# Splitting a token's two expert rows into a lower and an upper one, and normalising layer 2's attention on GpSimd

### Which function is being tuned?

```python
# layer 2, attention
scores = einsum('bqhd,bkhd->bhqk', q, k) / TEMP
attn = softmax(scores, axis=-1)
out = einsum('bhqk,bkhd->bqhd', attn, v).reshape(b, sq, 1024) @ Wo + bo + residual
# layers 1 to 3, experts (in layer 3 an expert takes at most 640 rows)
idx = top_k(router(x), 2)
y = shared(x) + sum over the two experts e of weight[e] * expert_e(x)
```

### Which lines change?

The lower of a token's two rows is now first in the index, and the upper second. All lower rows are scattered before the upper ones, and the index is handed over before the gates are worked out. In layer 3 the first loads wait for the lower rows' scatters alone. Lower rows are gathered when all but the last 1, 1 and 3 tiles are stored, upper rows after the last. Tiles of layers 1 and 2 run H first, and units fill from the other end. The shared part is added to X beside the last four tiles. In layer 2's attention GpSimd multiplies a head's probabilities by its reciprocal sums ahead of their transposes, which lag three heads in place of two.

```diff
-T_LAG2 = 2
+T_LAG2 = 3
-TILES = {1: "FFH" * 7 + "FH", 2: "FFFH" * 5, 3: "FFH" * 8}
+TILES = {1: "HFF" * 7 + "HF", 2: "HFFF" * 5, 3: "FFH" * 8}
+LAST = {1: 1, 2: 1, 3: 3}
+PAIRS = TT // 2
...
         def ptrans_pe(pe, layer, b, k):
-            pe.wait_ge(s.p, b * NH + k + 1 + PS)
+            pe.wait_ge(s.pn, b * NH + k + 1)
...
+        def recip2_dve(dve, b, k):
+            s = att[2]
+            b, k = b + k // NH, k % NH
+            dve.wait_ge(s.p, b * NH + k + 1 + PS)
+            dve.reciprocal(rrec[:, :, k:k + 1], rsums(b, k, 1)).then_inc(s.rr, 1)
+        def pnorm2_pool(pool, b, k):
+            s = att[2]
+            b, k = b + k // NH, k % NH
+            pool.wait_ge(s.rr, b * NH + k + 1)
+            x = Srow[:, k % RS, :, :]
+            pool.tensor_tensor(x, x, rrec[:, :, k:k + 1].broadcast_to([P, TPB, SEQ]), ALU.mult).then_inc(s.pn, 1)
-        def spread2_pe(pe, b, g):
-        def widen2_act(act, b, g):
-        def spread2_act(act, b, g):
...
         def onorm2_dve(dve, b, g):
             dve.wait_ge(s.av, b * QUAD + g + 3)
-            dve.wait_ge(spread2_out, b * QUAD + g + 1)
-            dve.tensor_tensor(OT2[:, 2 * g:2 * g + 2, :], psum[:, 4, :].rearrange("p (c t) -> p c t", c=DC),
-                              Rsb2[:, :, :], ALU.mult).then_inc(s.on, 1)
+            dve.tensor_copy(OT2[:, 2 * g:2 * g + 2, :], psum[:, 4, :].rearrange("p (c t) -> p c t", c=DC)
+                            ).then_inc(s.on, 1)
...
         def att2_step_dve(dve, b, r, k, cur, prev, nxt):
             if cur:
                 max_dve(dve, 2, b, k)
+            if cur if k else prev:
+                recip2_dve(dve, b, k - 1)
...
         def routing_dve(dve, layer, n):
+            link(dve.tensor_tensor(t0, rows_, msk, ALU.mult))
+            link(dve.tensor_reduce(tok_f[:, 1, :], t0, AX.X, ALU.max))
+            link(dve.tensor_scalar(t1, msk, -4.0 * SKIP, 4.0 * SKIP, ALU.mult, ALU.add))
+            link(dve.tensor_tensor(t0, t0, t1, ALU.add))
+            link(dve.tensor_reduce(tok_f[:, 0, :], t0, AX.X, ALU.min))
+            link(dve.tensor_copy(s_idx[:, :, :], tok_f[:, 0:2, :]))
+            dve.sem_inc(moe.idx, 1)
...
         def moe_sp(sp, layer):
             def body(i, j, more):
                 if more:
+                    if layer == 3 and j == 1:
+                        sp.wait_ge(moe.sh, 16 * TT)
                     load(i, j + 2)
...
-            sp.wait_ge(moe.sc, 16 * TOPK * TT * layer)
+            sp.wait_ge(moe.sc, 16 * TOPK * TT * layer - (16 * TT if layer == 3 else 0))
...
         def moe_pool(pool, layer):
-            for t in range(TT):
-                for k in range(TOPK):
+            for k in range(TOPK):
+                for t in range(TT):
                     pool.indirect_dma_start(xrows[:, :], ...
+                                            ).then_inc(moe.sh if layer == 3 and k else moe.sc, 16)
+            pool.wait_ge(moe.idx, 2 * layer)
+            for q in range(2 * PAIRS):
+                k = q // PAIRS
+                if q % PAIRS == 0:
+                    stored = nt if k else nt - LAST[layer]
+                    for s in range(2):
+                        pool.wait_ge(moe.ys[s], 16 * (p_base(layer, s) + (stored + 1 - s) // 2) + 16)
+                if q >= 4:
+                    pool.wait_ge(moe.cb, 2 * TT * (layer - 1) + 2 * (q - 4) + 2)
+                upto = rows if k else P * UNIT[layer][nt - LAST[layer]]
+                for h in range(2):
+                    t = 2 * (q % PAIRS) + h
+                    pool.indirect_dma_start(YG[:, q % 4, h, :], None, yrows[0:upto, :],
+                                            bass.IndirectOffsetOnAxis(g_idx[:, k, t:t + 1], 0)).then_inc(moe.g[q % 4], 16)
...
         def moe_dve(dve, layer):
             def body(i, j, more):
+                last = isinstance(i, int) and i * per + j - (NT[layer] - 4)
+                if SHARED[layer] and isinstance(i, int) and last >= 0:
+                    xadd_dve_(dve, ACC, 4 + layer, 4, last, shared_in)
+                    if last == 3:
+                        dve.wait_ge(shared_in, 4 * layer)
                 if not gated:
+                    if not more:
+                        for q in range(4):
+                            combine_pair(dve, layer, q)
                     dve.wait_ge(moe.down, i * per + (tb + j + 1))
...
-            combine_dve(dve, layer)
+            combine_dve(dve, layer, 0 if ffn_shape(layer)[2] else 4)
```

More of the change, by code:

```diff
@@ L86, in first_unit @@
         else:
-            units.append(2 * full if kind == "F" else 2 * FULLS[layer] + half)
+            units.append(HALVES[layer] + 2 * full if kind == "F" else half)
         full, half = full + (kind == "F"), half + (kind == "H")
@@ L92 @@
 UNIT = {n: first_unit(n) for n in TILES}
+LAST = {1: 1, 2: 1, 3: 3}
+for _n in TILES:
+    assert UNIT[_n][NT[_n] - LAST[_n]] == max(UNIT[_n][w] for w in range(NT[_n] + 1 - LAST[_n]))
+PAIRS = TT // 2
 WROW = {1: 2 * DC * 704 + F1 * D, 2: DC * 1024 + F2 * D + F2 + D, 3: DC * 1024 + F3 * D}
@@ L248, in __init__ @@
                 if n == 2:
-                    s.pt, s.rx, s.on = sem("a2_pcopy"), sem("a2_widened"), sem("a2_onorm")
+                    s.pt, s.pn, s.on = sem("a2_pcopy"), sem("a2_pnorm"), sem("a2_ocopy")
                     return
@@ L283, in __init__ @@
             def __init__(s):
-                s.idx, s.sc, s.tr, s.xt, s.up, s.act, s.hid, s.down, s.y, s.cb = (
-                    sem(f"moe_{w}") for w in ("index", "scattered", "trans", "tcopy", "up", "act", "hid",
+                s.idx, s.sc, s.sh, s.tr, s.xt, s.up, s.act, s.hid, s.down, s.y, s.cb = (
+                    sem(f"moe_{w}") for w in ("index", "scattered", "scattered_high", "trans", "tcopy", "up", "act", "hid",
                                               "down", "y", "combined"))
@@ L613, in exp_act @@
                 acc = rsum[:, b, qt, k:k + 1] if isinstance(b, int) else rsum[:, bass.ds(b, 1), qt, k:k + 1]
-                ins = act.activation(Pb[:, k % PS, qt, :], psum[:, k % 2, qt * SEQ:(qt + 1) * SEQ], ACT.Exp,
+                ins = act.activation(Srow[:, k % RS, qt, :], psum[:, k % 2, qt * SEQ:(qt + 1) * SEQ], ACT.Exp,
                                      bias=nmax[:, k % PS, qt:qt + 1], scale=1.0, accum_out=acc)
@@ L624, in ptrans_pe @@
                     mm = pe.transpose(psum[:, 2 + k % 2, kt * SEQ + qt * P:kt * SEQ + (qt + 1) * P],
-                                      Pb[:, k % PS, qt, kt * P:(kt + 1) * P], ident[:, :])
+                                      Srow[:, k % RS, qt, kt * P:(kt + 1) * P], ident[:, :])
             mm.then_inc(s.t, 1)
@@ L632, in pcopy_dve @@
             s = att[layer]
-            dve.wait_ge(s.t, b * NH + k + 1 + PS)
+            dve.wait_ge(s.t, b * NH + k + 1 + RS)
             dve.wait_ge(s.av, b * QUAD + k // QUAD + 1)
@@ L1084, in stage2_pool, with att2_step_pool @@
             pool.tensor_copy(CTb[:, :, :], CT[:, :, bs(b)]).then_inc(staged2, 1)
+        def att2_step_pool(pool, b, r, k, cur, prev, nxt):
+            if nxt and k == 0:
+                stage2_pool(pool, b + 1)
+            if cur if k else prev:
+                pnorm2_pool(pool, b, k - 1)
         def att2_pool(pool):
             stage2_pool(pool, 0)
-            with pool.Fori(1, BATCH) as b:
-                stage2_pool(pool, b)
+            att2_loop(pool, att2_step_pool)
         def scores2_pe(pe, b, r, k):
@@ L1119, in pv2_pe @@
             mm.then_inc(s.av, 1)
-        def recip2_dve(dve, b, g):
+        def recip2_dve(dve, b, k):
             s = att[2]
-            dve.wait_ge(s.p, b * NH + QUAD * (g + 1) + PS)
-            dve.reciprocal(rrec[:, :, QUAD * g:QUAD * (g + 1)], rsums(b, QUAD * g, QUAD)).then_inc(s.rr, 1)
-        def spread2_pe(pe, b, g):
+            b, k = b + k // NH, k % NH
+            dve.wait_ge(s.p, b * NH + k + 1 + PS)
+            dve.reciprocal(rrec[:, :, k:k + 1], rsums(b, k, 1)).then_inc(s.rr, 1)
+        def pnorm2_pool(pool, b, k):
             s = att[2]
[L1128 to L1137, removed]
-        def widen2_act(act, b, g):
[L1140 to L1145, removed]
-        def spread2_act(act, b, g):
-            act.wait_ge(spread2, b * QUAD + g + 1)
-            act.activation(Rsb2[:, :, :], psum[:, 7, :].rearrange("p (c t) -> p c t", c=DC), ACT.Copy
-                           ).then_inc(spread2_out, 1)
+            b, k = b + k // NH, k % NH
+            pool.wait_ge(s.rr, b * NH + k + 1)
+            x = Srow[:, k % RS, :, :]
+            pool.tensor_tensor(x, x, rrec[:, :, k:k + 1].broadcast_to([P, TPB, SEQ]), ALU.mult).then_inc(s.pn, 1)
         def onorm2_dve(dve, b, g):
@@ L1165, in wo2_pe @@
                 pe.wait_ge(s.on, nb * QUAD + 2)
-                pe.wait_ge(spread2_out, nb * QUAD)
+                if not (isinstance(nb, int) and nb == 1):
+                    pe.wait_ge(wo2_out, nb * 1 - 1)
             for m in range(8):
@@ L1238, in build @@
         Y2_SQRT = 11
```

(136 more changed lines are left out.)

7 lines of the change are left out of this document (removed).

### Where does the old version spend its time?

The page is one execution under the profiler, slowest core; times in us unless marked ns, Lnnn a source line. Parts: engine busy times, 40 slices in busy tenths (PEclk is TensorE's granted clock), DMA queues, the critical chain, the costliest instruction groups (busy, mean ns, idle before and its releaser), DMA issues.

```text
span 2674.8 us, 39304 instructions
## 1 busy us (share of the span) xinstructions
PE 2245.8 (84%) x12662; PEld 1639.8 (61%) x12662; DVE 1076.6 (40%) x3428; ACT 949.5 (35%) x2257; POOL 577.1 (22%) x797
## 2 busy tenths in 40 slices
PE   3997688799999939998998699999996599819992
PEld 2664365556787826666665566678883266608982
DVE  5787466411222254545445521111005567512222
ACT  2885366111111114444444221222222277502220
POOL 2862484220000040000000040000006077140004
PEclk7998799799999969999999699999998899859996
DMA  6780674212665540000000211046652277112223
GB/s 141 126 174 18 99 131 59 96 39 99 203 204 183 181 143 1 1 1 1 0 1 1 83 67 38 0 138 230 208 183 73 40 124 115 54 66 91 98 91 104
DMA packets 135354, 247.65 MB, mean 93 GB/s; under 512 B 14800, under 2 KB 114684, under 8 KB 125760
## 3 DMA queue, kind: packets, MB, share of 16 engines
q1 hardware_dynamic: 126016, 221.42, 31.8%
q0 software_dynamic: 9216, 24.72, 2.9%
HBM read 192.94 MB, written 53.61 MB: 92 GB/s over the span
## 4 chain that ended last, share of the span: by engine, by line
PE 67%; DVE 7%; issue 6%; DMA 6%; POOL 6%; ACT 5%; SPq 1%; DVEq 0%; POOLq 0%; ACTq 0%
PE psum L1852 16%; PE psum L1865 11%; PE psum L1596 7%; PE psum L1610 6%; PE psum L1056 3%; PE psum L1101 3%; DMA arena<-yrows,Srow 2%; PE psum L1168 2%; PE psum L592 2%; PE psum L1116 2%; DMA arena<-parts 2%; PE psum L902 2%; PE psum L1049 2%; PE psum L652 2%; PE psum L624 2%
## 5 line engine op out<-in xcount | busy, mean ns | idle before, releaser
L1852 PE MATMUL psum<-arena 128*128 128x256 f32 (+1 forms) x2328 | 446.8, 350 | 3.0 <-DVE arena L1915 2.7
L1852 PEld LDWEIGHTS psum<-arena 128*128 128x128 f32 x2328 | 385.3, 191 | 60.1 <-issue 10.9
L1816 POOL DMA_INDIRECT arena<-yrows,Srow x96 | 93.1, 969 | 1067.0 <-DMA yrows<-arena 1038.7
L1865 PE MATMUL psum<-arena 128*128 128x256 f32 x1336 | 309.9, 383 | 0.0
L552 DVE CUSTOM_DVE_ANT_0 Srow<-psum,biasL 128x256 f32<-128x256 f32 (+1 forms) x640 | 221.9, 393 | 129.5 <-PE psum L535 125.9
L1865 PEld LDWEIGHTS psum<-arena 128*128 128x128 f32 x1336 | 244.1, 190 | 46.0 <-issue 17.7
L1927 DVE TENSOR_TENSOR arena<-arena,psum 128x256 f32<-128x256 f32 (+1 forms) x234 | 87.9, 376 | 413.6 <-ACT arena L1901 413.6
L605 ACT ACTIVATE PTb<-psum 128x512 f32<-128x512 f32 (+1 forms) x384 | 213.2, 560 | 97.7 <-PE psum L592 95.0
L592 PE MATMUL psum<-ident,Srow 128*128 128x128 f32 x1408 | 224.5, 279 | 3.3 <-ACT PTb L605 2.1
L535 PE MATMUL psum<-arena 96*128 96x256 bf16 (+1 forms) x768 | 148.2, 278 | 77.2 <-DMA arena<-parts 74.1
L579 ACT ACTIVATE Srow<-Srow,nmax 128x256 f32<-128x256 f32 (+1 forms) x384 | 165.8, 483 | 83.9 <-DVE nmax L552 83.9
(11 more groups left out here) (279 smaller groups left out, 3080.6 us busy)
## 6 DMA issues: line engine op xcount, KB each, us to landing
arena<-parts SPq DMA_DIRECT2D x288, 128.0 KB, 6.1
arena<-in_f1r SPq DMA_DIRECT2D x23, 1408.0 KB, 6.3
arena<-in_f2r SPq DMA_DIRECT2D x20, 1156.0 KB, 5.7
arena<-in_f2r SPq DMA_DIRECT2D x20, 1024.0 KB, 5.0
arena<-in_f1r SPq DMA_DIRECT2D x23, 768.0 KB, 4.9
parts<-HT SPq DMA_DIRECT2D x32, 384.0 KB, 3.1
arena<-xrows SPq DMA_DIRECT2D x46, 256.0 KB, 4.6
yrows<-arena SPq DMA_DIRECT2D x46, 256.0 KB, 2.2
```

Of the source, the lines that this page charges most:

```text
L1816: pool.indirect_dma_start(YG[:, t % 4, k, :], None, yrows[0:rows, :], bass.IndirectOffsetOnAxis(g_idx[:, k, t:t + 1], 0)).then_inc(moe.g[t ...
L1852: mm = pe.matmul(psum[0:w, bank + bk, 0:tok], wv[:, kc, k * P:k * P + w], XT[:, s, kc, 0:tok], start=(kc == 0), stop=(kc == DC - 1))
L1865: mm = pe.matmul(psum[:, 4 + s, t * D:(t + 1) * D], hidT[0:w, k, t * P:(t + 1) * P], d[0:w, k, :], start=(k == 0), stop=(k == nf - 1))
```

### How long did it take before?

| what | before |
|---|---|
| median of 3 runs | 2670.09 us (2662.97 to 2672.68) |
| the profiled execution, its span | 2676.58 us, 2674.8 us |
| busy: PE, DVE, ACT, POOL | 84%, 40%, 35%, 22% |
| a batch of layer 2's attention (1147.62 to 1208.42): PE, DVE, ACT, POOL busy | 60.80 us: 54.99, 31.25, 29.29, 0.61 |
| layer 3's GpSimd product of 128x512 (L569) | 1064 ns |
| first gather of layers 1, 2, 3 | at 947.88, 2017.37, 2626.53 us |
| layer 1, an F tile on PE: up, down | 8.83 us, 5.77 us |
| layer 2, an F tile on PE: up, down | 6.91 us, 6.91 us |

### What happened to the run time?

Run time went down by 3.0%.

The changed kernel takes 2588.74 us (median of 4 runs, 2585.70 to 2595.08) beside 2671.39 us of the kernel before: a ratio of 0.9697, 95% interval 0.9679 to 0.9715. Run again with the experiments it took 2593.08 us, ratio 0.9704 (0.9687 to 0.9721). It is faster by 77 to 83 us, where 82 were forecast.

What follows compares the result with a forecast made beforehand. TensorE was taken to bound layer 2's attention (55.0 of a batch's 60.8 us), and all four gains to lie on the path. 24 + 24 + 41 - 3 = 86 us, 2670 - 86 = 2584, said as 2588 us, between 2560 and 2622.

Steps and rivals of the forecast that it cites:

- The attention: Layer 2's attention: removed transposes and widening steps, GpSimd's product on an almost idle engine; 3 us for eight batches, 24 us.
- small stalls: Whole kernel: allowance that moved the forecast from the summed 2584 us to 2588 us.
- The ends of the expert layers: Layers 1 to 3: early lower-row gathers hide 14 us each in layers 1 and 2, 13 in layer 3; 41 us.
- The front of layer 3: Layer 3's start: 16 scatters leave the path, 20.4 us, and gates behind the index save some 3.5; sum 24 us.
- Layer 1's routing: Layer 1: VectorE's longer tail of routing delays the shared expert by about 3 us.
- up to 3.9 us: Layer 2's attention: most a batch could gain without transposes and waiting before them; 3 counted, the longer lag's drain taken off.
- The other side: Reciprocal blocking VectorE's queue adds 1 us to each of 128 heads, uneven tiles starve on weights: 2690 us; slower 0.03.

### Why was the prediction right, and where one term was off?

The main cause is the 32 indirect DMAs of each expert layer, which GpSimd sends out one after the other while TensorE has no expert work: half of them now overlap with expert tiles. With the lower rows gathered only after all stores the kernel took 2635.04 us in place of 2593.08, so the early gathers are worth 42.0 us; with layer 3's loads held for the upper rows' scatters it took 2611.59 us, so starting on the lower rows alone is worth 18.5 us. Layer 2's attention adds 15.4 us (2608.51 us with the old one). With all three undone the kernel took 2669.27 us, 0.9994 of the time before: what else is in the change nets nothing measurable.

The forecast of 2588 us beside 2588.74 is closer than its terms deserve. The attention fell 8.6 us short of its 24; 4 us had been allowed for small stalls, and the kernel's second median, 2593.08 us, is 5 us above the forecast.

- **The ends of the expert layers: right.** The forecast was 14, 14 and 13 us. The traces show 15.8, 14.5 and 12.8, and gathering the lower rows only after all stores cost 42.0 us together, where 41 were forecast. The step that carried it was to ask not when gathers may start but when the ring has room: four pairs fit, and the next need VectorE, whose last products come before TensorE's last ones. In layer 3 GpSimd waits 14.00 us on the full ring, and the upper rows start 10.3 us after the last product's end in place of 3.0: 7.3 us of 20 stay on the path, where 7 were forecast.
- **The front of layer 3: right.** Forecast 24 us, of which 20.4 for 16 scatters 1.28 us apart and 3.5 for gates moved behind the index. The trace shows 23.5 us; holding the first loads for the upper rows' scatters too brought 20.24 us of TensorE's waiting back, which leaves some 3.3 us for the gates.
- **Layer 1's routing: right in size.** VectorE's operations behind the index delay the shared expert by 2.5 us; 3 were forecast.
- **The attention: right that the transposes were worth removing, too large in size, and one cost left out.** The forecast was 3 us for each of eight batches, 24 us. A middle batch fell from 60.8 us to between 58.1 and 59.1 where the clock held, and the part alone was worth 15.4 us. The term that was mis-sized is "up to 3.9 us" a batch, the 2.45 us of busy time of the transposes' own group and 1.45 us of waiting before them, of which 3 were counted. The step that failed is that GpSimd's product, put on an almost idle engine, was priced at nothing for the others. A group's busy time holds what overlaps with the neighbouring matmuls in the pipeline: TensorE's own fell by only 2.02 us a batch. And of the 1.5 us of waiting 1.1 came back at other places: the scores' wait for the exponential grew from 3.4 to 4.1 us a batch, and 0.4 us of waiting for VectorE's copy is new. TensorE's timeline shows where, in a pair of heads with no other matrices to fill it, first before the change, then after (L1101 and L1109 are the scores, L1135 the transposes that went, L1124 the product with V):

```profile
1184.28 1.13 PE L1101 MATMUL psum<-arena 64*128 64x256 f32 x8 [0.68 <-ACT Srow L614]
...
1188.31 0.60 PE L1135 MATMUL psum<-ident,arena 128*128 128x128 f32 x4
1189.99 1.14 PE L1101 MATMUL psum<-arena 64*128 64x256 f32 x8 [1.09 <-ACT Srow L614]
```
```profile
1161.28 1.14 PE L1109 MATMUL psum<-arena 64*128 64x256 f32 x8 [0.74 <-ACT Srow L617]
...
1163.87 1.95 PE L1124 MATMUL psum<-PTb,ACC 128*64 128x256 f32 x16 [0.43 <-DVE PTb L639]
1167.54 1.14 PE L1109 MATMUL psum<-arena 64*128 64x256 f32 x8 [1.73 <-ACT Srow L617]
```

From scores to scores the pair takes 6.26 us after and 5.71 before, although four transposes went: here the chain of scores, maximum and exponential sets the pace, and a transpose taken out becomes waiting. The chain itself grew too. The next scores wait for the exponential of the pair's second head, this waits for the head's maximum, and the maximum stands in VectorE's queue behind two sums of two tiles. Timelines of VectorE and GpSimd in the same pair, before and then after (L544 and L547 are the maximum, L1227 and L1219 the sums):

```profile
1185.46 0.69 DVE L544 TENSOR_REDUCE nmax<-psum 128x2 f32<-128x512 f32 x1 [1.07 <-PE psum L1101]
...
1186.67 0.68 DVE L1227 TENSOR_TENSOR xtmp<-xtmp,biasL 128x512 f32<-128x512 f32 x1
...
1188.11 0.68 DVE L544 TENSOR_REDUCE nmax<-psum 128x2 f32<-128x512 f32 x1
```
```profile
1162.46 0.69 DVE L547 TENSOR_REDUCE nmax<-psum 128x2 f32<-128x512 f32 x1 [0.71 <-PE psum L1109]
...
1163.31 1.04 POOL L1142 TENSOR_TENSOR Srow<-Srow,rrec 128x512 f32<-128x512 f32 x1 [2.03 <-DVE rrec L1134]
...
1163.73 1.17 DVE L1219 TENSOR_TENSOR xtmp<-xtmp,biasL 128x512 f32<-128x512 f32 x1
...
1165.66 0.68 DVE L547 TENSOR_REDUCE nmax<-psum 128x2 f32<-128x512 f32 x1
```

Beside GpSimd's product the first sum takes 1.17 us in place of 0.68. With it, and 0.07 us that the new reciprocal puts ahead of the copy, the second maximum starts 3.20 us after the first in place of 2.65: the 0.55 us by which the pair grew. The pair comes six times in the attention; it took 5.61 to 5.81 us in each trace with the old attention and 6.16 to 6.36 in each with the new one as it stands. With the reciprocal put behind the copy, GpSimd's product started later and met the second sum instead: that one took 1.30 us, and the pair of this batch 6.38. So the 2.4 us of a batch are 2.1 us at the group of transposes that had the wait before it, 0.44 us at each of two groups where TensorE was the limit, and 0.55 us lost at the fourth.

- **The other side did not come.** The fear was that VectorE's queue, blocked by each head's reciprocal, would add 1 us a head. With the reciprocal put behind the copy the kernel took 2604.69 us, 11.6 us more, so the reciprocal ahead of it is not what holds the queue. What GpSimd's product cost in VectorE's queue on the path is the 0.55 us a batch, not 1 us a head. The 2690 us of that side do not follow from its terms either: 1 us for each of 128 heads on top of 2584 would be 2712. Nor did the turned tile order starve on weights, since with the three parts undone but that order kept the time was that of before.

### What carries over to other kernels?

Where one engine sends many small indirect DMAs between two stages, sort them so that the first half needs nothing of the last tiles and the next stage's first tiles need only that half; then size the gain by when the ring has room again, not by when the data are there. Price matrices taken from a pipelined engine by how far they put off the start of the next product (here 0.44 us for a group of four transposes that was busy for 0.60), and look in each stretch for the wait that ends last there: what goes from a stretch that a chain through other engines sets turns into idle time. Work put on an idle engine is not free either: ask which instructions of its neighbours run beside it, and whether the path stands behind them. Take one profile's difference in an untouched stretch for chance until a second execution shows it.

### What did the runs show of the hardware that had not been expected?

TensorE's clock after the same idle stretch is not the same in each execution. After layer 2's attention it did nothing for 13.28 us in each trace. In the kernel before, the stretches up to its next expert work show granted clocks of 0.50, the 1.2 GHz level, and the logits' last 32 products took 6.62 us; in the first trace of the changed kernel two of these stretches had 0.86 and 0.83, and they took 5.60 us. The second trace of the same kernel showed 6.62 us again, and 34.4 us for a stretch that had taken 28.2. The same holds ahead of all three expert layers. The transposes and logits there, 24 such stretches in the eight traces, took 21.15 us at a granted 0.50 in 19 cases, 18.0 us at 0.59 in two and 14.9 us at 0.73 in three, although the idle time before them was the same in every trace: 6.76, 13.28 and 5.55 us in layers 1, 2 and 3. One execution can thus differ from the next by 6.3 us at each of these places. What decides it the runs do not show. Columns as in the other stretches, the first trace of the changed kernel:

```profile
1470.00:1475.00 5.00, 0.00 (x0) 0.00 (x0) 4.01 (x12) 0.31 (x1) 2.20 (x1) 0.50 0.36 70
1475.00:1480.00 5.00, 1.94 (x8) 1.57 (x8) 4.87 (x12) 3.21 (x7) 1.31 (x1) 0.50 0.95 405
1480.00:1485.00 5.00, 4.72 (x38) 4.35 (x38) 1.38 (x2) 2.22 (x5) 0.00 (x0) 0.86 0.97 416
1485.00:1490.00 5.00, 5.00 (x40) 5.00 (x40) 0.83 (x2) 2.17 (x3) 0.00 (x0) 0.83 0.63 213
```

GpSimd's product slows some of VectorE's operations, and one of them stands ahead of what the path waits for. Groups of two batches, the same sum of two tiles in SBUF before and after:

```profile
L1227 DVE TENSOR_TENSOR xtmp<-xtmp,biasL 128x512 f32<-128x512 f32 x4 | 2.7, 687 | 0.3 <-DVE xtmp L1227 0.3
```
```profile
L1219 DVE TENSOR_TENSOR xtmp<-xtmp,biasL 128x512 f32<-128x512 f32 x4 | 3.7, 930 | 0.3 <-DVE xtmp L1219 0.3
L547 DVE TENSOR_REDUCE nmax<-psum 128x2 f32<-128x512 f32 x33 | 22.6, 686 | 33.7 <-PE psum L1109 33.4 <-issue 0.3
```

The mean went from 687 to 930 ns: of a batch's two sums the one beside the product took 1165 to 1170 ns in this trace, the other 692. The maximum, read from PSUM, stayed at 686. The Trainium skill, page "GPSIMD Engine Reference", section "Key points", says that GpSimd shares its SBUF interfaces with VectorE and contends with VectorE's instructions that have two SBUF inputs; the two rows agree.

A gather took 2.7 us (median) from issue to landing and a scatter 2.4. By the Trainium skill, page "DMA: Bandwidth & Descriptors", section "Anatomy of one DMA — SWDGE (gpsimd) path", such a DMA has about 2.0 us of fixed cost and a share by size; an estimate by that page for 128 KB is 2.3 us, which the scatters come near, and the gathers exceed by 0.4 us.
